# The weights of the max-score matmuls come from a permuted copy of q

### What is the reference?

```python
qkvt = x @ W_qkv                                   # x is the normalised embedding
q, k, v, t = jnp.split(qkvt, 4, axis=-1)           # each split into 8 heads
dots = jnp.einsum('bhid,bhjd->bhij', q, k) * scale
attn1 = jax.nn.softmax(dots, axis=-1)
out1 = jnp.einsum('bhij,bhjd->bhid', attn1, v)
```

### Which lines change?

ScalarE writes one more tile, `q_for_max`: after the copy of a half of `q_hi` it copies that half again, with the 512 columns regrouped so that the 128 queries of one maximum lie side by side. The matmuls of the maxima take their weights from it and wait for this copy instead of for `q_hi`. The tile is one buffer for all units, so the copy also waits until the maxima of the same half of the unit before are through. There are 32 such copies of 128 x 512.

```diff
             pe.append((s0 + x + 0.9, (kind, u, half)))
             act.append((s0 + x + 1.2, (kind, u, half)))
+            if kind == "q":
+                act.append((s0 + x + 1.3, ("qm", u, half)))
             dve.append((s0 + x + 1.5, (kind, u, half)))
...
+        qm = sb("q_for_max", [P, SEQ], F32R)
...
+                    elif kind == "qm":
+                        n = 2 * u + part
+                        act.wait_ge(hi_done, HI_DONE["q", u, part])
+                        if u > 0:
+                            act.wait_ge(max_full, TPB * (n - 1))
+                        nc.scalar.activation(qm[:, cols(part)].rearrange("p (t m) -> p m t", t=QUAD),
+                                             qh[p][:, cols(part)].bitcast(F32).rearrange("p (m t) -> p m t", t=QUAD), ACT.Copy).then_inc(qm_done, 1)
...
                         if t % (TPB // 2) == 0 and kt == 0:
-                            pe.wait_ge(hi_done, HI_DONE["q", u, t // (TPB // 2)])
+                            pe.wait_ge(qm_done, 2 * u + t // (TPB // 2) + 1)
                         for a, r in enumerate(heads):
-                            queries = qh[p][r, cols(t // QUAD)][:, t % QUAD::QUAD]
-                            last = nc.tensor.matmul(max_tile(n)[:, a, :], queries, kh[p][r, cols(kt)], start=True, stop=True)
+                            last = nc.tensor.matmul(max_tile(n)[:, a, :], qm[r, t * P:(t + 1) * P], kh[p][r, cols(kt)], start=True, stop=True)
                         last.then_inc(max_full, 1)
```

More of the change, by code:

```diff
@@ L323, in phase_attention @@
         max_full, red_done, neg_set = sem("max_full"), sem("red_done"), sem("neg_set")
-        first_sums, key_sums = sem("first_sums"), sem("key_sums")
+        first_sums, key_sums, qm_done = sem("first_sums"), sem("key_sums"), sem("qm_done")
         o_copied, rcp_done, norm_done = sem("o_copied"), sem("rcp_done"), sem("norm_done")
```

### What did one profiled run look like?

The page is one execution under the profiler, slowest core; times in us unless marked ns, Lnnn a source line. Parts: engine busy times, 40 slices in busy tenths (PEclk is TensorE's granted clock), DMA queues, the critical chain, the costliest instruction groups (busy, mean ns, idle before and its releaser), DMA issues. The chain is left out here.

```text
span 979.0 us, 16438 instructions
## 1 busy us (share of the span) xinstructions
PE 864.1 (88%) x5976; PEld 527.5 (54%) x5976; DVE 577.7 (59%) x850; ACT 446.9 (46%) x700; POOL 671.4 (69%) x399
## 2 busy tenths in 40 slices
PE   0789998999999989999999899999999965627996
PEld 0345554655566545555565455555655534417996
DVE  1567677665755676656557766575566404634664
ACT  1344564544444545445446544454445422504664
POOL 3638887777876868778667577776678750663675
PEclk9899999999999999999999999999999995557999
DMA  5200111000011110000000000000001015233331
GB/s 163 70 1 2 39 32 46 12 13 12 12 29 29 34 28 12 12 13 12 12 13 12 12 12 13 12 12 13 13 12 23 13 23 205 87 130 86 92 91 33
DMA packets 48633, 36.42 MB, mean 37 GB/s; under 512 B 32043, under 2 KB 39591, under 8 KB 48560
## 3 DMA queue, kind: packets, MB, share of 16 engines
q1 hardware_dynamic: 43728, 22.83, 9.3%
q0 software_dynamic: 4832, 12.63, 4.1%
HBM read 27.00 MB, written 8.10 MB: 36 GB/s over the span
## 5 line engine op out<-in xcount | busy, mean ns | idle before, releaser
L457 POOL TENSOR_TENSOR psum_keys<-psum_keys,probs 128x1024 f32<-128x1024 f32 x192 | 467.5, 2435 | 191.6 <-ACT probs L481 176.0
L534 DVE TENSOR_REDUCE mx<-max_scores 128x2 f32<-128x1024 f32 x252 | 308.0, 1222 | 227.6 <-PE max_scores L664 227.5
L481 ACT ACTIVATE probs<-scores 128x1024 f32<-128x1024 f32 x256 | 249.6, 1024 | 239.3 <-PE scores L646 239.2
L677 PE MATMUL values<-probs,v 128*64 128x512 f32 x1024 | 243.8, 597 | 0.0
L664 PE MATMUL max_scores<-k_hi,q_hi 64*128 64x512 f32 x504 | 133.8, 527 | 23.8 <-DVE mx L534 23.0
L664 PEld LDWEIGHTS max_scores<-k_hi,q_hi 64*128 64x128 f32 x504 | 78.2, 307 | 137.3 <-issue 83.6
L677 PEld LDWEIGHTS values<-probs,v 128*64 128x64 f32 x1024 | 70.5, 138 | 115.6 <-issue 108.1
L646 PE MATMUL scores<-max_rows,ones_rows 64*128 64x512 f32 x512 | 102.0, 395 | 0.0
L642 PE MATMUL scores<-q_lo,k_hi 64*128 64x512 f32 x512 | 101.7, 393 | 0.0
L640 PE MATMUL scores<-q_hi,k_hi 64*128 64x512 f32 x512 | 101.4, 392 | 0.0
L644 PE MATMUL scores<-q_hi,k_lo 64*128 64x512 f32 x512 | 101.0, 391 | 0.0
(11 more groups left out here) (143 smaller groups left out, 892.1 us busy)
## 6 DMA issues: line engine op xcount, KB each, us to landing
den<-den_inverse_rows SPq DMA_DIRECT2D x64, 128.0 KB, 3.0
xs<-sorted_rows SPq DMA_DIRECT2D x39, 129.0 KB, 2.1
expert_weights<-experts SPq DMA_DIRECT2D x8, 578.0 KB, 7.4
sorted_rows<-pad_row_s SPq DMA_DIRECT2D x9, 129.0 KB, 3.3
max_rows<-neg_max SPq DMA_DIRECT2D x64, 2.0 KB, 2.0
den_by_query<-den SPq DMA_DIRECT2D x64, 2.0 KB, 2.0
den_inverse_rows<-den_by_query SPq DMA_DIRECT2D x64, 2.0 KB, 1.8
out<-row_out,row_id POOLq DMA_INDIRECT x39, 2.6
```

The source lines that it names most:

```text
L457: nc.gpsimd.tensor_tensor(ps[half][:], ps[half][:], pr[:, g % RING, :], ALU.add).then_inc(key_sums, 1)
L481: nc.scalar.activation(pr[:, g % RING, :], s_ps[g % 2][:], ACT.Exp, scale=SCALE).then_inc(exp_done, 1)
L534: nc.vector.tensor_reduce(mx2[:, t, :, kt], max_tile(STEPS * u + 2 * t + kt), AX.X, ALU.max).then_inc(red_done, 1)
L677: last = nc.tensor.matmul(o_ps[r, :], vb[p][:, kt, r], pr[:, g % RING, cols(a)], start=(kt == 0), stop=(kt == TPB - 1))
```

### How long did it take before?

| what | value |
|---|---|
| time, median of 3 runs | 978.99 us (978.81 to 979.25) |
| the profiled execution's own time | 981.09 us |
| its span | 979.0 us |
| busy share: TensorE / weight loads / VectorE / ScalarE / GpSimd | 88% / 54% / 59% / 46% / 69% |
| TensorE busy between 450 and 650 us | 193.95 of 200 us, granted clock 0.99 |
| ScalarE and GpSimd busy in the same stretch | 98.33 and 140.51 us |

### What was predicted before the run?

TensorE was taken to bound the attention. From 979.0 us, loads save 15.4 and the first unit adds 0.7, giving 964.3; with 0.7 us allowed for small stalls the forecast was 965.0 us, range 962.0 to 971.0 us.

### Did it help?

The edit saved 0.5% of the run time.

The changed kernel takes 975.17 us (median of 5, 973.68 to 975.64) beside 979.25 us of the kernel before (median of 5): a ratio of 0.995, 95% interval 0.9933 to 0.9967. It is faster, but by 4.1 us where 14 us were forecast.

The account below looks back on a forecast made before the run.

Parts of the forecast that it names:

- TensorE's own stream: Through the attention TensorE sets the time, busy 97% from 450 to 650 us; the change is worth what it removes there.
- a shorter exposed weight load: At the first maximum of each step pair, load to next matmuls takes 0.34 instead of 0.46 us: 128 x 0.12 = 15.4 us.
- the new copy is never waited for after the first unit: In later units the ScalarE copy finishes before the maxima need it; only the first unit pays about 0.7 us.
- the copy just fits: In each unit's first half, a 0.6 to 0.75 us copy fits between q copy's end (490.62) and maxima load (491.62 us).
- slow scattered write: Copy takes 2.2 us or more, first maxima of 16 units wait 1.2 us or more; near 983 us; slower: chance 0.04.
- +0.7 us for the first unit: In the first unit nothing lies between q copy and maxima, so the new copy is waited for, about 0.7 us.
- +0.7 us for small stalls: Allowance of 0.7 us for small stalls at the units other than the first.

### Why was the prediction wrong?

The prediction named the right bound (TensorE's own stream) and the right gain (a shorter exposed weight load), and its sum was 10 us too good: 14.0 us were forecast and 4.1 us measured. The step that failed is that the new copy is never waited for after the first unit. The copy takes 1.12 us, not the 0.60 to 0.75 us that were put down for it, and the late maxima cost 4.4 us. Two further misses come on top: 3.5 us for TensorE's clock, which had no term, and 2.9 us by which the gain of the loads was put too high.

- **What the load is worth: right at the pair, a little high in the sum.** The prediction took 0.12 us for each of 128 maxima that follow fp32 matmuls, 15.4 us. In the changed kernel a typical step pair is 0.12 us shorter: the weight load takes 183 ns instead of 306 ns (medians). With contiguous weights and no copy the kernel took 963.92 us beside 980.01 us, near the forecast 965.0 us, but 3.25 us of that came before the first exponential, with more time at full clock. There the step pairs without a clock difference gained 12.5 us, not 15.4: the step from the second to the third pair of each unit, where a maximum may wait for VectorE, gave 0.04 us on average instead of 0.12, and the first unit's maxima come before the loop. That this kernel came out near the forecast is partly luck: the time at full clock made up for the gain that was missing.
- **That the copy just fits: wrong, and the first cause.** The prediction gave the copy 0.60 to 0.75 us, from the copy of q out of PSUM, into a slot of 1.00 us. It takes 1.12 us, because it writes with a stride of 512 bytes: written in order, with waits and reads unchanged, the same copy took 0.63 us, 15 of the 16 waits for it went, and the kernel took 968.55 us beside 980.01 us. With 1.12 us the first maximum of 15 of the 16 units is held back; in the trace of one unit its load starts 1.25 us after the q copy instead of 1.00 us. Against the kernel with contiguous loads and no copy, these pairs lose 2.61 + 1.81 = 4.4 us. With the copy alone and the old loads they lost 4.20 us and the ordinary pairs nothing (0.19 us in all), and that kernel took 985.7 us beside 980.01 us. The prediction had named a slow scattered write as its strongest risk, but only as a case of 2.2 us or more, not as a part of the likely one. The Trainium skill, "SBUF — State Buffer", section "Door 1: The DMA port swizzle", says that each access that crosses into a new 16-byte line of SBUF pays a penalty. The 306 against 183 ns of the load and the 1.12 against 0.63 us of the copy agree with it, though no run here varied the stride to find the length of a line. The Trainium skill, "ScalarE: Activation LUTs", section "What ACT_TABLE_LOAD costs", gives an activation 186 ns + 0.833 ns for each element, by which 512 elements are an estimate of 0.61 us. The in-order copy at 0.63 us agrees, the permuted one at 1.12 us does not, and the measurement decides.
- **What was not in the sum: TensorE's clock, the second cause.** At each of three batch borders TensorE waits 3.2 to 3.35 us for VectorE, in both kernels, and from about the end of most of these waits it runs for a while at 1.2 GHz. Much of the wait is VectorE's own delay by GpSimd: an operation on 128 x 8 values takes 1.18 us beside a GpSimd operation and 0.17 us without. The changed kernel spent about 14.0 us there at the lower level, the kernel before about 7.2 us. Step pairs in which this differs, at the borders and at the start, came out 3.16 us longer where three typical pairs would have been 0.36 us shorter: 3.5 us. That the slow stretches need the waits is shown: with 2.8 us of extra matmuls in each wait the granted clock stayed at 1.00 at all three borders and the changed kernel fell from 975.17 to 967.74 us. A wait does not always bring one: in the five profiles without extra matmuls a stretch at 1.2 GHz followed 12 of the 14 border waits of 3.2 to 3.4 us, and did not follow the one wait of 2.37 us. The Trainium skill, "TensorE: Matmul & The Clock Gate", section "HAM oscillation", describes a kernel whose waits for DMA between bursts of matmuls end with the clock dropped. These traces agree in 12 waits of the 14, with VectorE in the place of the DMA.
- **The sum as measured.** The forecast was -15.4 us by the loads, +0.7 us for the first unit and +0.7 us for small stalls. Measured, up to the last step pair of the attention: -12.5 us by the loads, +4.4 us by the late copy, +3.5 us by the clock, together -4.6 us (smaller differences of up to 0.6 us each cancel); between the two profiles it is 4.65 us there, and the median times differ by 4.1 us. The 0.7 us for the first unit was not measured apart: before the first exponential the load, the copy and the clock come together, and the changed kernel is 0.57 us ahead there.
- **What stays open.** Why the slow stretches of the changed kernel are longer, with waits that are nearly equal (3.23 and 3.35 us at the first border), is not settled. The kernel with contiguous loads and no copy had about 10.8 us of them at the borders, the one with the copy and the old loads 10.4 us, the one with the copy in order 7.2 us, this last with one wait of 2.37 us; so they do not go by the late copy alone. So the 3.5 us are the clock's, but no run shows which part of the change brought them. That VectorE's reductions hold back the third pair of a unit is read from the trace and was not tried.

### What carries over to other kernels?

A saving on the critical engine needs its price checked with the write pattern it will have: here the copy that makes the loads contiguous pays for the stride itself, and a slot of 1.00 us that fits a contiguous copy of 0.63 us is too short for the permuted one of 1.12 us, at 0.28 to 0.29 us each of 15 times. Where an engine waits for a producer only at the first tile of a unit, look at the distance between the end of that producer and that first use, not at the producer's mean load: ScalarE was half idle, and the late copy still cost a third of the gain. And when TensorE has waits like the ones here, of 3.2 to 3.4 us, its granted clock belongs in the sum: look at it window by window before costing anything at full rate.

### What did the runs show of the hardware?

- A weight load of 64 x 128 fp32r with neighbouring columns 16 bytes apart takes 306 ns, a contiguous one 183 ns. Behind another fp32r matmul the difference is hidden: the next matmuls start 0.23 us after those before, with either load. Behind fp32 matmuls it is exposed: from the start of the load to the score pass that follows the maximum it is 0.46 against 0.34 us.
- ScalarE copies 128 x 512 fp32 from SBUF to SBUF in 0.63 us in order, and in 1.12 us with writes 512 bytes apart and reads in order.
- Matmuls that compute nothing of use, put into three waits, made the kernel before 6.4 us faster (974.28 beside 980.65 us); 4.1 us of it lie in the attention, where the granted clock at two borders rose from 0.91 to 1.00. Not all of that is the clock: the pair at the first border, with 1.00 in both, became 0.6 us shorter too, where one VectorE operation took 0.17 us instead of 1.18.
- A VectorE operation on 128 x 8 fp32 values took 1.18 us at the 18 batch borders of the seven profiles where a GpSimd operation on 128 x 512 ran beside it, and 0.17 us at the three where none did. Beside GpSimd it ended within 0.05 us after GpSimd's.
